# Correction of a triangular solve in two f16 products, norm applied ahead of the transposition, heads summed in PSUM

### Which function is being tuned?

```python
def step(S, inp):                       # one token, all heads
    q_t, k_t, v_t, g_t, b_t, s_t = inp
    S = jnp.where(s_t, 0.0, S)
    S = S * jnp.exp(g_t)[..., None, None]
    kv = jnp.einsum('bhk,bhkv->bhv', k_t, S)
    delta = (v_t - kv) * b_t[..., None]
    S = S + k_t[..., :, None] * delta[..., None, :]
    o = jnp.einsum('bhk,bhkv->bhv', q_t, S)
    return (S, o)
...
y = o * jax.nn.silu(zh)
y = y * jax.lax.rsqrt(jnp.mean(y * y, axis=-1, keepdims=True) + EPS) * norm_w
return y.reshape(Bb, Ll, HV * DV) @ Wout
```

### What was edited?

The residual step AW no longer multiplies f32 A with f32 W. A is kept as an f16 copy (`Ah`) and an f16 rest (`Al`, A less the copy), W0 is written in f16 (`W_half`), and two f16 products add up in PSUM. The copy moves from ScalarE to GpSimd, which also makes the rest. GpSimd multiplies y by its norm (`YN`) ahead of the transposition; the output projection then sums both heads in PSUM, for both chunks in one bank, and VectorE adds the bank to `acc` in one instruction, where there were four multiply-adds. The decay of K1 is one instruction for both heads, where there were two. The orders of all four engines are new. All parts but the tables of the order:

```diff
-         + [("W0", 0), ("AW", 0), ("CO", 0), ("X", 1), ("W0", 1), ("AW", 1), ("CO", 1), "O", "YT", "SS"])
-ALL = 130
+         + [("W0", 0), ("AW", 0), ("CO", 0), ("X", 1), ("W0", 1), ("AW", 1), ("CO", 1), "O", "SS", "YN", "YT"])
+ALL = 120
...
-    (("O", 0, 0), -1, [15, 20, 22]),
-    (("O", 0, 1), -1, [66, 59, 62]),
...
+    (("O", 0, 0), -1, [19, 21]),
+    (("O", 1, 0), -1, [33, 34]),
+    (("O", 2, 0), -1, [112, 95]),
+    (("O", 3, 0), -1, [94, 81]),
...
-    "K1": [("product", "pe", 0), ("decay", "dve", 1), ("diagonal", "pool", 1), ("float16", "act", 2)],
+    "K1": [("product", "pe", 0), ("decay", "dve", 1), ("diagonal", "pool", 1), ("float16", "pool", 2), ("rest", "pool", 2)],
     "V": [("transpose", "pe", 0), ("half", "act", 0), ("full", "act", 1)],
-    "O": [("project", "pe", 1), ("add0", "dve", 1), ("add1", "dve", 2)],
+    "O": [("project", "pe", 1), ("add", "dve", 1)],
...
+        Al_last = own("Al_last", [P, B, 2, P], f16)
+        Al = [(Rh[b][:, :, 1, :], Al_last[:, b, :, :]) for b in range(B)]
+        W_half = [AP1[b][:, 0, 0, :].bitcast(f16).rearrange("p (h t) -> p h t", h=2) for b in range(B)]
...
+                def half_copy(b, r, m, i):
+                    pool.wait_ge(diag_done[b], i * 2 + 2)
+                    if not first(i):
+                        pool.wait_ge(pe_step[b], pe_at(("CO", 1), i - 1))
+                    apart(pool)
+                    nc.gpsimd.tensor_copy(Ah[b][:, :, 0, :], AP0[b][:, :, 0, 0:P]).then_inc(ah_done[b], 1)
+                    nc.gpsimd.tensor_copy(Ah[b][:, :, 1, :], AP1[b][:, :, 0, :]).then_inc(ah_done[b], 1)
+
+                def rest_of(b, r, m, i):
+                    pool.wait_ge(ah_done[b], i * 2 + 2)
+                    if not first(i):
+                        pool.wait_ge(pe_step[b], pe_at(("AW", 1), i - 1))
+                    apart(pool)
+                    nc.gpsimd.tensor_tensor(Al[b][0], AP0[b][:, :, 0, 0:P], Ah[b][:, :, 0, :],
+                                            ALU.subtract).then_inc(rest_done[b], 1)
+                    nc.gpsimd.tensor_tensor(Al[b][1], AP1[b][:, :, 0, :], Ah[b][:, :, 1, :],
+                                            ALU.subtract).then_inc(rest_done[b], 1)
+
...
+                    elif st == "YN":
+
+                        pool.wait_ge(pool_step[b], pool_at("SS", i))
+                        whole = y[b][:, :, :, :].rearrange("p a c t -> p (a c) t")
+                        nc.gpsimd.tensor_tensor(
+                            whole, whole, rs[b][:, :].rearrange("p (u o) -> p u o", o=1).to_broadcast((P, 4, P)),
+                            ALU.mult).then_inc(pool_step[b], 1)
...
-                    elif name == "float16":
-
-                        act.wait_ge(diag_done[t], i * 2 + 2)
-                        if not first(i):
-                            act.wait_ge(pe_step[t], pe_at(("CO", 1), i - 1))
-                            act.wait_ge(pool_step[t], pool_at("T0", i - 1))
-                        nc.scalar.copy(Ah[t][:, :, 0, :], AP0[t][:, :, 0, 0:P]).then_inc(ah_done[t], 1)
-                        nc.scalar.copy(Ah[t][:, :, 1, :], AP1[t][:, :, 0, :]).then_inc(ah_done[t], 1)
...
                     elif st[0] == "W0":
                         act.wait_ge(pe_step[b], pe_at(st, i))
-                        if st[1] == 0 and not first(i):
-                            act.wait_ge(dve_step[b], dve_at("SS", i - 1))
-                        elif st[1] == 0:
-
-                            act.wait_ge(G_out, 16)
-                            act.wait_ge(masks_done, 1)
-                        nc.scalar.copy(W[b][:, :, st[1], :], PS[b][:, 0:2 * P].rearrange("p (h t) -> p h t", h=2)).then_inc(
+                        act.wait_ge(rest_done[b], i * 2 + 2)
+                        nc.scalar.copy(W_half[b], PS[b][:, 0:2 * P].rearrange("p (h t) -> p h t", h=2)).then_inc(
                             act_step[b], 1)
                     elif st == "YT":
                         if first(i) and b == 0:
                             act.wait_ge(eps_done, 2)
                         act.wait_ge(pe_step[b], pe_at(st, i))
-                        if not first(i):
-                            act.wait_ge(acc_chain[b], i * 2)
-                        else:
+                        if first(i):
 
                             act.wait_ge(G_out, 16)
...
-                        h, at = int(name[3]), acc[:, 2 * t + hf, :]
-                        if h == 0:
-                            dve.wait_ge(pj_full[r], m + 1)
-                            dve.wait_ge(pool_step[t], pool_at("SS", i))
-                        else:
-                            dve.wait_ge(acc_chain[t], i * 2 + hf + 1)
-                        nc.vector.scalar_tensor_tensor(at, PJ[r][:, h * D:(h + 1) * D], rs[t][:, 2 * h + hf:2 * h + hf + 1],
-                                                       at, ALU.mult, ALU.add).then_inc(
-                            pj_free[r] if h else acc_chain[t], 1)
+                        dve.wait_ge(pj_full[r], m + 1)
+                        nc.vector.tensor_tensor(
+                            acc[:, 2 * t:2 * t + 2, :], PJ[r][:, :].rearrange("p (c d) -> p c d", c=2),
+                            acc[:, 2 * t:2 * t + 2, :], ALU.add).then_inc(pj_free[r], 1)
...
-                        for h in {"decay0": [0], "decay1": [1], "decay": [0, 1]}[name]:
+                        if name == "decay":
+
+                            both_heads = PJ[r][:, 0:2 * width].rearrange("p (o a t) -> p o a t", o=1, a=2)
+                            of_head = Ex[s][:, :, of:of + width].rearrange("p h (o t) -> p h o t", o=1)
+                            last = nc.vector.tensor_tensor(
+                                to[t][:, :, :, :], both_heads.to_broadcast((P, 2, 2, width)),
+                                of_head.to_broadcast((P, 2, 2, width)), ALU.mult)
+                        else:
+                            h = int(name[-1])
                             last = nc.vector.tensor_tensor(
                                 to[t][:, h, :, :], PJ[r][:, 0:2 * width].rearrange("p (a t) -> p a t", a=2),
                                 Ex[s][:, h:h + 1, of:of + width].to_broadcast((P, 2, width)), ALU.mult)
...
                     elif st[0] == "CO":
                         dve.wait_ge(pe_step[b], pe_at(st, i))
-                        nc.vector.tensor_tensor(W[b][:, :, st[1], :], W[b][:, :, st[1], :],
+                        if first(i) and st[1] == 0:
+
+                            dve.wait_ge(G_out, 16)
+                            dve.wait_ge(masks_done, 1)
+                        nc.vector.tensor_tensor(W[b][:, :, st[1], :], W_half[b],
                                                 PS[b][:, 0:S].rearrange("p (h t) -> p h t", h=2),
                                                 ALU.add).then_inc(dve_step[b], 1)
...
-                        tok = (2 * t + hf) * P
-                        for h in range(2):
-                            last = nc.tensor.matmul(PJ[r][:, h * D:(h + 1) * D], yT[:, h, tok:tok + P],
-                                                    wO[:, h, :], start=True, stop=True)
+                        for c in range(2):
+                            tok = (2 * t + c) * P
+                            for h in range(2):
+                                last = nc.tensor.matmul(PJ[r][:, c * D:(c + 1) * D], yT[:, h, tok:tok + P],
+                                                        wO[:, h, :], start=(h == 0), stop=(h == 1))
...
                     elif st[0] == "AW":
                         c = st[1]
                         pe.wait_ge(act_step[b], act_at(("W0", c), i))
+                        pe.wait_ge(rest_done[b], i * 2 + 1 + c)
                         for h in range(2):
-                            a = AP1[b][:, h, 0, :] if c else AP0[b][:, h, 0, 0:P]
-                            last = nc.tensor.matmul(PS[b][:, cols(2 + h)], a, W[b][:, h, c, :], start=True, stop=True)
+                            nc.tensor.matmul(PS[b][:, cols(2 + h)], Ah[b][:, h, c, :], W_half[b][:, h, :],
+                                             start=True, stop=False)
+                            last = nc.tensor.matmul(PS[b][:, cols(2 + h)], Al[b][c][:, h, :], W_half[b][:, h, :],
+                                                    start=False, stop=True)
...
                     elif st == "YT":
-                        pe.wait_ge(dve_step[b], dve_at("O", i))
+                        pe.wait_ge(pool_step[b], pool_at("YN", i))
```

More of the change, by code:

```diff
@@ L83 @@
     "pe": [
[4 rows of a table removed]
[4 rows of a table added]
     ],
     "act": [
[4 rows of a table removed]
[4 rows of a table added]
     ],
     "dve": [
[4 rows of a table removed]
[4 rows of a table added]
     ],
     "pool": [
[L102 to L105, removed]
+        [2, 38, 39, 41],
+        [12, 124, 127, 128],
+        [29, 138, 139, 140],
+        [31, 141, 145, 146],
     ],
 }
```

(25 more changed lines are left out.)

### What does the profiler show before the change?

The page is one execution under the profiler, slowest core; times in us unless marked ns, Lnnn a source line. Parts: engine busy times, 40 slices in busy tenths (PEclk is TensorE's granted clock), DMA queues, the critical chain, the costliest instruction groups (busy, mean ns, idle before and its releaser), DMA issues. The chain is left out here.

```text
span 1282.3 us, 31891 instructions
## 1 busy us (share of the span) xinstructions
PE 1204.2 (94%) x10716; PEld 991.3 (77%) x10716; DVE 1025.1 (80%) x2233; ACT 977.9 (76%) x1807; POOL 685.9 (53%) x805
## 2 busy tenths in 40 slices
PE   5569999999999999999999999999999968989996
PEld 3246888888888888888888888888888857778885
DVE  5548898999999999999898989999998855553335
ACT  3659998999998999998999999999989623244432
POOL 1254666656666566565756666666665321035552
PEclk9779999999999999999999999999999998979999
DMA  3110102010101011110202020101010002011100
GB/s 98 46 44 15 51 8 62 18 49 16 49 16 49 16 49 29 37 49 16 66 0 66 0 66 16 49 16 49 16 49 9 2 10 82 1 50 50 49 0 33
DMA packets 52764, 44.87 MB, mean 35 GB/s; under 512 B 14288, under 2 KB 48336, under 8 KB 52720
## 3 DMA queue, kind: packets, MB, share of 16 engines
q1 hardware_dynamic: 51744, 44.20, 11.6%
q10 hardware_dynamic: 976, 0.10, 0.1%
HBM read 43.11 MB, written 1.18 MB: 35 GB/s over the span
## 5 line engine op out<-in xcount | busy, mean ns | idle before, releaser
L909 DVE SCALAR_TENSOR_TENSOR cv<-PJ,cw,cv 128x510 f32<-128x510 f32 (+2 forms) x384 | 284.3, 741 | 14.2 <-ACT cv L635 10.4
L726 ACT CAST both<-PS 128x512 f16<-128x512 f32 x320 | 185.5, 585 | 30.0 <-PE PS L1084 29.4
L926 DVE TENSOR_TENSOR Zn<-PS,lev 128x256 f16<-128x256 f32 x384 | 155.4, 419 | 36.9 <-PE PS L1073 35.4
L544 POOL TENSOR_TENSOR sq<-KQ 128x512 f32<-128x512 f32 x64 | 66.6, 1040 | 166.9 <-ACT ln L670 85.1
L889 DVE TENSOR_TENSOR AP<-PJ,Ex 128x512 f32<-128x512 f32 (+1 forms) x256 | 130.8, 548 | 15.8 <-PE PJ L1035 13.5
L1049 PE MATMUL PJ<-wO,yT 128*128 128x256 f32 x512 | 137.6, 393 | 0.0
L1084 PE MATMUL PS<-both,Zn 128*128 128x64 f16 x1536 | 129.9, 193 | 0.2 <-DVE Zn L926 0.2
L876 DVE SCALAR_TENSOR_TENSOR acc<-PJ,rs,acc 128x256 f32<-128x256 f32 x256 | 121.8, 477 | 2.7 <-PE PJ L1049 0.6
L1082 PE MATMUL PS<-Zn,both 128*128 128x64 f16 x1280 | 114.3, 193 | 6.2 <-POOL both L588 4.5
L1084 PEld LDWEIGHTS PS<-both,Zn 128*128 128x128 f16 x1536 | 101.1, 98 | 21.6 <-issue 13.7
L1073 PEld LDWEIGHTS PS<-both,Ah 128*128 128x128 f16 x1536 | 79.8, 98 | 47.8 <-issue 27.0
(11 more groups left out here) (198 smaller groups left out, 3582.0 us busy)
## 6 DMA issues: line engine op xcount, KB each, us to landing
Gb<-g_rows SPq DMA_DIRECT2D x32, 512.0 KB, 4.5
wA<-in_L_attn_Wqkv SPq DMA_DIRECT2D x64, 128.0 KB, 2.2
wZ<-in_L_attn_Wz SPq DMA_DIRECT2D x16, 256.0 KB, 2.7
wO<-in_L_attn_Wout SPq DMA_DIRECT2D x16, 256.0 KB, 2.7
wg<-in_L_ffn_Wg SPq DMA_DIRECT2D x8, 256.0 KB, 2.8
wu<-in_L_ffn_Wu SPq DMA_DIRECT2D x8, 256.0 KB, 3.1
wd<-in_L_ffn_Wd SPq DMA_DIRECT2D x8, 256.0 KB, 2.7
acc<-in_x SPq DMA_DIRECT2D x2, 512.0 KB, 5.6
```

Of the source, the lines that this page charges most:

```text
L726: nc.scalar.copy(new_columns(both[b], st[1]), PS[b][:, :].rearrange("p (x b w) -> p x b w", x=2, w=1 << st[1])).then_inc(act_step[b], 1)
L909: nc.vector.scalar_tensor_tensor(cv[hf][:, :, s:S], src, cw[:, t, TAPS - 1 - s:TAPS - s], cv[hf][:, :, s:S], ALU.mult, ALU.add).then_inc(p ...
L926: nc.vector.tensor_tensor(parted(Zn[:, b, n - 1, :, :], n, 0), packed(PS[b][:, 0:4 * H], n), mask.to_broadcast((P, 4, H >> n, 1 << n)), AL ...
```

### How fast was the old version?

| | |
|---|---|
| time, median of 3 runs | 1282.61 us (1281.93 to 1285.77) |
| the profiled execution's own time, its span | 1284.13 us, 1282.3 us |
| busy over the span: PE, DVE, ACT, POOL | 94%, 80%, 76%, 53% |
| mean granted TensorE clock | 0.973 |

### What happened to the run time?

New time over old: 0.9885, so faster.

The kernel after takes 1268.63 us (median of 4, 1267.88 to 1271.18) beside 1283.34 us for the kernel before on the same chip; the ratio is 0.9885, 95% interval 0.986 to 0.991. That is 14.7 us faster, where 24 us had been forecast. The profiled execution has a span of 1269.4 us beside 1282.3 us, 12.9 us less.

What follows compares the result with a forecast made beforehand. TensorE, busy 199.96 of 200 us in the attention, was taken to bound the kernel. From 1282.6 us, 26 us came off for f16 products and 2 us were added for the drain: about 1259 us, range 1238 to 1288 us.

Steps and rivals of the forecast that it cites:

- TensorE sets the round: Attention rounds: TensorE, busy 199.96 of 200 us, bounds the kernel; f16 product pairs remove about 1.6 us a round.
- All of it shortens the round: Attention rounds: the 1.6 us saved on TensorE's residual products counts in full, 26 us over 16 rounds.
- VectorE's relief: Off TensorE's path: VectorE swaps 16 adds for four wider ones, about 4.8 us less of some 55.7 us a round.
- GpSimd becomes nearly full, but stays under TensorE: Attention rounds: GpSimd gains up to 17 us on 37.5 us, so 52 to 55 us in a 58.4 us round.
- The rival, a GpSimd that sets a round of 61.5 us: GpSimd, in order, waits some 7 us a round, delays copies and rests; about 1307 us; chance of slower 0.19.
- The norm ahead of the transposition: Drain after the last round: one multiplication and a hand-over lengthen it by some 2 us.

### Why the forecast had the right direction, and where its sum failed

The main cause of the measured outcome: the correction in f16 products shortens a round of TensorE, from 60.08 to 58.82 us, and the drain behind the last round, grown from 8.4 to 16.8 us, takes back part of what fifteen rounds gain. The kernel went from 1283.3 to 1268.6 us; 1259 us had been forecast. Between the profiled executions the gain is 12.9 us where 24 had been forecast, and two terms make up the difference: the rounds gave 21.2 us in the place of 26, and the drain became 8.4 us longer in the place of 2.

- *TensorE sets the round, and a pair of f16 products in place of an f32 product takes 1.6 us off it.* The size of the step was right: a pair steps 0.11 us, an f32 product 0.22 us, which makes 1.8 us a round. That it is these products, and not the relieved engines or the new orders, is shown by the f32 product put back alone: the round was 60.14 us again, and the kernel took 1293.3 us, 8.6 us more than the kernel before beside it.
- *All of it shortens the round, 26 us in 16 rounds.* This step failed: a round became 1.26 us shorter, 18.9 us in fifteen, though the products are worth 1.8 us. VectorE, in its fixed order, waited 1.4 us a round (16.7 us from 200 to 920 us) for loads of projection weights in front of its casts, and the correction's add behind the first cast came 0.5 us late for TensorE, which idled 2.4 of 200 us where it had idled none. The kernel before waited for such loads too, 11.8 us in the same stretch, but its TensorE waited for nothing behind them. The loads were issued in the order 2, 0, 1, 3 and cast in the order 0, 1, 2, 3. With the loads put in the order of the casts, and nothing else changed, the round fell to 57.89 us and the kernel to 1256.1 us. The gain of that, 12.6 us, is more than the shortfall of the rounds. What of it would also have come without the f16 products was not tried, and with it the round is 2.2 us shorter than before, 0.4 us more than the products are worth; where these come from was not traced.
- *VectorE's relief, forecast at 4.8 us a round, lies off the path.* This was half right. VectorE's busy time fell by 3.1 us a round (55.8 to 52.7 us). By itself that shortened nothing (60.14 us a round with the f32 product back). But with two more sums in front of each output add, 5.4 us a round whose results nothing reads, the round grew to 61.01 us, and the kernel took 1309.7 us, slower than before the change. VectorE was then busy 185.6 of 200 us, as before the change (185.8), and TensorE waited 2.3 us a round for its results: in that order, with the waits that it brings, 93% was VectorE's limit. The busy share alone does not tell: with the loads in the order of the casts VectorE is busy 185.9 of 200 us too, and TensorE waits for none of its results. That the f16 products pay only together with the relief is shown for the sums at this place, not for VectorE's load in general.
- *GpSimd becomes nearly full, but stays under TensorE.* It held. GpSimd is busy 167.85 of 200 us, 49.4 us a round, under the forecast 52 to 55 us, since a copy of A in f16 took 401 ns, a rest (A less that copy) 677 ns and the norm 1041 ns. Once the loads were in the order of the casts, taking nearly all of the rests away left the round at 57.87 us beside 57.89 us. The rival, a GpSimd that sets a round of 61.5 us, is out.
- *The norm ahead of the transposition lengthens the drain by some 2 us.* The term was mis-sized: 8.4 us. The forecast counted one multiplication and a hand-over. But with the norm goes everything it needs into the chain of a sequence, squares, their sum, the power and the product, and the last two sequences go through GpSimd one behind the other: TensorE waited 2.56 and then 3.72 us for them. In the second wait its granted clock fell (mean 0.74), and the output projection that followed ran at 0.54 of full speed, 6.75 us for 16 records. With products put into these waits the clock stayed at 1.00, the same 16 records took 3.69 us and the drain 13.3 us. So of the 8.4 us some 3.5 are the clock's and 4.9 the waits themselves. A gain of the whole time was not shown with it (1268.2 us).

The Trainium skill, "TensorE: Matmul & The Clock Gate", section "Part 1: The HAM clock gate", calls the throttled clock the default state, from which activity releases it. The two drains agree with it: 0.54 behind idle waits, 1.00 with the waits filled.

### What carries over to other kernels?

When several engines run fixed orders near their limits, an engine at 93% busy can hold up the fullest one, and at the same 93% in another order it need not: look at what each waits for in its order before calling an engine off the path. After a gain on the fullest engine, ask for the first wait that this engine did not have before, and follow it back; here it led through an add and a cast to a load that was issued second and needed first. And what is moved ahead of a step, to be hidden in the loop, is paid in full in the drain, with the clock that falls in its waits.

### What did the runs show of the hardware that was not expected?

A VectorE cast from SBUF to SBUF can be held up by GpSimd: the cast of 128x256 elements took 0.28 us, and 1.35 us where it started just behind the start of a GpSimd addition of 1.27 us and ended behind it (with the loads in the order of the casts). In the kernel before, 45 of the 60 casts started while GpSimd ran nothing and took 0.28 to 0.30 us. In the kernel after all 60 started inside a GpSimd instruction, and 57 of them ended 0.15 us behind the end of one. The median went from 290 to 443 ns; the adds of VectorE that read PSUM kept their length (416 and 417 ns for the correction's add). The Trainium skill, "GPSIMD Engine Reference", section "1. Specifications", says that GpSimd shares its SBUF interfaces with VectorE and names instructions in a two-port mode among those that contend. That the cast is held up agrees with such contention; in which mode it ran, the trace does not show.

Less work on one engine made the kernel slower: with nearly all of the rests gone from GpSimd the round went from 58.82 to 59.23 us, as the same late loads then stood in front of another step. With the loads in the order of the casts it was 57.87 us.
